# Feed-forward column chains in two halves beside other work, and a second product in 32 bits

### What is the reference?

```python
def plin(x, w, b):
    return expmap0(logmap0(x) @ w + b)
...
attn_out = plin(_from_heads(out_h), w_o, b_o)
attn_t = g_msa * logmap0(attn_out)
x = mobius_add(residual, expmap0(attn_t))
residual = x
xn = layer_norm(logmap0(x))
xm = expmap0(xn * (1 + sc_mlp) + sh_mlp)
ff = plin(plin(xm, w_f1, b_f1), w_f2, b_f2)      # 256 -> 1024 -> 256
ff_t = g_mlp * logmap0(ff)
return mobius_add(residual, expmap0(ff_t))
```

### Which lines change?

- The chain from the attention's result to the clamped input of the feed-forward is cut into steps (classes `FirstVector` and `FirstScalar`) and runs for two halves of 8 tiles. Tiles 0 to 7 (`half`) run in `attend`: beside batch 3, the last, and in its tail. Tiles 8 to 15 (`rest`) run in `feed_forward` beside batches 0 and 1.
- The chain behind the second product runs for tiles 0 to 7 beside batches 2 and 3, and for tiles 8 to 15 at the end.
- The second product takes its 32-bit operands as they are, in four passes. The split of `w_f2` and of the transposed hidden tiles is gone; ScalarE copies the transposed tile, and also the product's result, which VectorE did.
- The two weights of the feed-forward are loaded during attention into parts of `QKV` that are dead. The low part of `w_f1` is made by VectorE, not GpSimd.
- The result's transposes use four buffers in place of two. Semaphores are freed by `cleanup_on_exit`.

```diff
+class FirstVector:
+    def __init__(self, dve, r, columns, a, z):
+        self.c = lambda n: r.C[:, n, a:z]
...
+    def move(self, t):
+        r = self.r
+        self.dve.wait_ge(r.scaled, t + 1)
+        self.dve.scalar_tensor_tensor(r.X1(t), r.X[:, t, :], r.C[:, 4, t:t + 1], r.XU[:, t, :], ALU.mult, ALU.add).then_inc(r.moved, 1)
...
+class FirstScalar:
+    def length(self):
+        self.rsqrt(self.c(10), self.c(9), self.c(20))
+    def gained(self):
+        self.rsqrt(self.c(13), self.c(12), self.c(20))
+    def tangent(self):
+        self.arrive()
+        self.act.activation(self.c(15), self.c(14), ACT.Tanh).then_inc(self.r.cols_done, 1)
+        self.act.preload_act_table_set("natural_log_exp_and_others")
+    def scale(self, t):
+        r = self.r
+        if t == self.tiles[0]:
+            self.arrive()
+        self.act.activation(r.XU[:, t, :], r.XU[:, t, :], ACT.Copy, scale=r.C[:, 5, t:t + 1]).then_inc(r.scaled, 1)
...
 # attend, sync
+                sp.wait_ge(attn_turned, 2 * NT)
+                for n, w in enumerate((w_f1, w_f2)):
...
+                    sp.dma_start(raw, w.rearrange("(k p) n -> p k n", p=P)).then_inc(ff_in[n], 16)
 # attend, scalar, in the loop over a batch's 16 groups n
+                    if i == LAST and n == 0:
+                        half.length()
+                    if i == LAST and n == 2:
+                        half.gained()
+                    if i == LAST and n == 4:
+                        half.tangent()
+                    if i == LAST and 7 <= n < 11:
+                        half.scale(2 * n - 14)
+                        half.scale(2 * n - 13)
+                    if i == LAST and n == 13:
+                        half.norm()
+                    if i == LAST and n == 14:
+                        half.logs()
+                half.spread()
                 for j in range(NT):
                     square_o(B - 1, j)
                 rsqrt(HR[:], SSH[:], LT[:])
+                for t in range(4):
+                    half.square(t)
                 rsqrt(c(1), c(0), c(20))
+                for t in range(4, HALF):
+                    half.square(t)
+                half.clamp()
 # attend, vector
+                    if i == LAST and 8 <= n < 12:
+                        for t in (2 * n - 16, 2 * n - 15):
+                            half.move(t)
+                        for t in (2 * n - 16, 2 * n - 15):
+                            half.stats(t)
...
 # feed_forward, tensor
-                            for wp, hp in PRODUCTS:
-                                mm = pe.matmul(bank(j, 0, D), HTR[hp][:, j % 2, n * P:n * P + P], W2[wp][:, n, :],
-                                               start=(n == 0 and wp + hp == 0), stop=(n == 7), skip_group_check=True)
+                            mm = pe.matmul(bank(j, 0, D), HT[:, j % 2, n * P:n * P + P], W2[:, n, :], start=(n == 0), stop=(n == 7),
+                                           skip_group_check=True)
...
 # feed_forward, vector: batch i, place n beside its products
+                def beside(i, n):
+                    if i == 0:
+                        if n == 0:
+                            rest.ask_length()
+                        elif n == 2:
+                            rest.ask_gained()
+                        elif n == 3:
+                            rest.ask_tangent()
+                        elif n == 4:
+                            rest.ask_scale()
+                        elif n == 5:
+                            for t in range(HALF, HALF + 4):
+                                rest.move(t)
+                            for t in range(HALF, HALF + 4):
+                                rest.stats(t)
+                        elif n == 6:
...
+                            rest.ask_norm()
+                    elif i == 1:
...
+                    elif i == 2:
...
+                    else:
...
                     for j in range(NT - 1):
                         add_bias(j)
-                    for j in range(NT):
-                        dve.wait_ge(h_high, i * NT + j + 1)
-                        dve.tensor_tensor(HTR[1][:, j % 2, :], PS[:, 4:6, :].rearrange("p a b -> p (a b)"),
-                                          HTR[0][:, j % 2, :].bitcast(F32), ALU.subtract).then_inc(h_low, 1)
-                        if j == 0:
-                            add_bias(NT - 1)
-                        else:
-                            copy_out(j - 1)
-                    copy_out(NT - 1)
+                        beside(i, j)
+                    add_bias(NT - 1)
+                    for n in range(3, 7):
+                        beside(i, n)
+                ask_out(HALF, W)
...
```

More of the change, by code:

```diff
@@ new lines, in ask_logs, with series @@
+    def ask_logs():
+        newton(c(1), c(0), c(16))
+        link(dve.tensor_tensor(c(2), c(0), c(1), ALU.mult))
+        ask(dve.tensor_scalar(c(2), c(2), MAX_TANH, None, ALU.min))
+    def series():
+        link(dve.tensor_tensor(c(16), c(2), c(2), ALU.mult))
+        link(dve.tensor_scalar(c(17), c(16), 1.0 / 15, None, ALU.mult))
+        for odd in (13, 11, 9, 7, 5, 3):
+            link(dve.scalar_tensor_tensor(c(17), c(17), 1.0 / odd, c(16), ALU.add, ALU.mult))
+        link(dve.scalar_tensor_tensor(c(17), c(17), 1.0, c(2), ALU.add, ALU.mult))
+        link(dve.tensor_scalar(c(18), c(2), 0.25, None, ALU.is_lt))
@@ new lines, in factor, with norm_columns, add_factors, ask_tangent @@
+    def factor():
+        newton(c(6), c(5), c(16))
+        link(dve.tensor_tensor(c(18), c(17), c(6), ALU.mult))
+    return ask_norm, ask_logs, series, ask_spread, factor
+def norm_columns(dve, columns, c, BS, MV, meanwhile):
+    ask_norm, ask_logs, series, ask_spread, factor = norm_parts(dve, columns, c, BS, MV)
+    ask_norm()
+    meanwhile(0)
+    ask_logs()
+    series()
+    ask_spread()
+    meanwhile(1)
+    factor()
+def add_factors(dve, columns, c, first):
+    link, ask, answered, newton, clamp, count = columns
+    def ask_tangent():
+        newton(c(13), c(12), c(17))
+        ask(dve.tensor_tensor(c(14), c(12), c(13), ALU.mult))
+    def ask_scale():
+        answered()
+        link(dve.tensor_tensor(c(17), c(15), c(13), ALU.mult))
+        link(dve.tensor_tensor(c(18), c(17), c(17), ALU.mult))
+        link(dve.tensor_tensor(c(18), c(18), c(11), ALU.mult))
+        link(dve.tensor_tensor(c(19), c(17), c(16), ALU.mult))
+        link(dve.tensor_scalar(c(19), c(19), 2.0, 1.0, ALU.mult, ALU.add))
+        link(dve.tensor_tensor(c(2), c(19), c(18), ALU.add))
+        link(dve.tensor_tensor(c(3), c(22), c(18), ALU.mult))
+        link(dve.tensor_tensor(c(3), c(3), c(19), ALU.add))
+        link(dve.tensor_scalar(c(3), c(3), EPS, None, ALU.max))
+        link(dve.reciprocal(c(3), c(3)))
+        link(dve.tensor_tensor(c(4), c(2), c(3), ALU.mult))
+        link(dve.tensor_scalar(c(5), c(22), -1.0, 1.0, ALU.mult, ALU.add))
+        link(dve.tensor_tensor(c(5), c(5), c(3), ALU.mult))
+        if first:
+            link(dve.tensor_tensor(c(5), c(5), c(10), ALU.mult))
+        ask(dve.tensor_tensor(c(5), c(5), c(17), ALU.mult))
+    return ask_tangent, ask_scale
@@ L181, in norm_scalars @@
+@dataclass
+class Residual:
+    C: object
+    X: object
+    XU: object
+    X1: object
+    ada: object
+    BS: object
+    MV: object
+    junk: object
+    scaled: object
+    moved: object
+    counted: object
+    centred: object
+    u_ready: object
+    u_squared: object
+    u_clamped: object
+    dve_step: object
+    act_step: object
+    cols_ready: object
+    cols_done: object
 def norm_scalars(act, arrive, rsqrt, done, c):
@@ L848, in _ @@
                             dots(i - 1, j)
+                    if i == LAST and n == 0:
+                        dve.wait_ge(dotted, 2 * HALF)
+                        half.ask_length()
+                    if i == LAST and n == 2:
+                        half.ask_gained()
+                    if i == LAST and n == 4:
+                        half.ask_tangent()
+                    if i == LAST and n == 6:
+                        half.ask_scale()
+                    if i == LAST and 8 <= n < 12:
[3 more added lines that the diff above has]
+                            half.stats(t)
+                    if i == LAST and n == 12:
+                        half.ask_norm()
+                    if i == LAST and n == 14:
+                        half.ask_logs()
+                        half.series()
                 i = B - 1
                 copy_o(G // 4 - 1)
+                half.ask_spread()
                 for j in range(NT):
@@ L855, in _ @@
                 ask_heads(i)
+                half.factor()
+                for t in range(4):
+                    half.centre(t)
+                for t in range(4):
+                    half.modulate(t)
                 ask_rows()
+                for t in range(4, HALF):
+                    half.centre(t)
+                for t in range(4, HALF):
+                    half.modulate(t)
```

(183 more changed lines are left out.)

453 lines of the change are left out of this document (242 added, 211 removed).

### Where does the old version spend its time?

How to read it: one execution, slowest core, us unless ns; L and a number is a source line. 1 busy time by engine, 2 the same in 40 slices (tenths; PEclk the granted TensorE clock), 3 DMA queues, 4 the chain that set the end, 5 groups by cost and what they waited for, 6 DMA issues and landing times. The chain is left out here.

```text
span 2258.1 us, 77535 instructions
## 1 busy us (share of the span) xinstructions
PE 2053.8 (91%) x31937; PEld 1654.1 (73%) x31937; DVE 1572.1 (70%) x8502; ACT 833.3 (37%) x2939; POOL 9.3 (0%) x6
## 2 busy tenths in 40 slices
PE   6799924952999999999999999999899999999998
PEld 3423313851899999999999999999777777678887
DVE  5756476456788888888888888887565555665665
ACT  2386743444222222222222222222221221265664
POOL 0000010000000000000000000000000000000000
PEclk9899966985555555555555555555599999999999
DMA  2000010001000000000000000000100000021320
GB/s 101 8 1 1 1 49 1 1 0 52 8 13 13 8 13 13 13 9 13 13 13 8 13 13 8 9 4 4 40 1 1 0 1 1 1 66 47 107 80 38
DMA packets 25594, 44.57 MB, mean 20 GB/s; under 512 B 4244, under 2 KB 17172, under 8 KB 24984
## 3 DMA queue, kind: packets, MB, share of 16 engines
q1 hardware_dynamic: 25240, 39.62, 5.4%
HBM read 37.52 MB, written 2.10 MB: 18 GB/s over the span
## 5 line engine op out<-in xcount | busy, mean ns | idle before, releaser
L1351 PE MATMUL gate_sums<-reset_parts,u_parts 128*128 128x4 f16 x6144 | 280.2, 170 | 2.8 <-DVE reset_parts L1533 0.9
L1351 PE MATMUL gate_sums<-fresh_parts,u_parts 128*128 128x4 f16 x6144 | 279.6, 169 | 1.8 <-DVE fresh_parts L1547 0.4
L1351 PEld LDWEIGHTS gate_sums<-fresh_parts,u_parts 128*128 128x128 f16 x6144 | 236.7, 106 | 53.5 <-DVE fresh_parts L1547 1.3
L1331 PE MATMUL gate_sums<-x_parts,w_x_parts 128*128 128x64 bf16 x2304 | 267.6, 230 | 0.0
L1351 PEld LDWEIGHTS gate_sums<-reset_parts,u_parts 128*128 128x128 f16 x6144 | 237.8, 107 | 29.7 <-DVE reset_parts L1533 4.6
L1408 ACT ACTIVATE r_gate<-gate_sums 128x8 f32<-128x8 f32 x512 | 91.0, 178 | 442.6 <-PE gate_sums L1351 442.6
L1351 PE MATMUL gate_sums<-state_parts,u_parts 128*128 128x4 f16 x6144 | 252.5, 168 | 0.0
L1351 PE MATMUL gate_sums<-kept_parts,u_parts 128*128 128x4 f16 x6144 | 245.2, 168 | 0.0
L1351 PEld LDWEIGHTS gate_sums<-state_parts,u_parts 128*128 128x128 f16 x6144 | 220.7, 105 | 0.0
L1351 PEld LDWEIGHTS gate_sums<-kept_parts,u_parts 128*128 128x128 f16 x6144 | 202.9, 105 | 14.9
L1413 ACT ACTIVATE candidate<-gate_sums 128x8 f32<-128x8 f32 x512 | 91.0, 178 | 218.0 <-PE gate_sums L1351 218.0
(11 more groups left out here) (444 smaller groups left out, 3994.0 us busy)
## 6 DMA issues: line engine op xcount, KB each, us to landing
e_weights_raw<-in_l SPq DMA_DIRECT2D x16, 1024.0 KB, 7.5
next_weights<-in_l SPq DMA_DIRECT2D x28, 256.0 KB, 2.7
x_tokens<-in_x SPq DMA_DIRECT2D x1, 2048.0 KB, 12.1
ff_out<-in_l SPq DMA_DIRECT2D x2, 1024.0 KB, 6.3
next_raw<-in_l SPq DMA_DIRECT2D x2, 1024.0 KB, 7.2
out_t<-xt SPq DMA_DIRECT2D x2, 1024.0 KB, 3.9
w_ada_sb<-in_l SPq DMA_DIRECT2D x1, 1536.0 KB, 6.6
w_qkv_sb<-in_l SPq DMA_DIRECT2D x1, 768.0 KB, 13.5
```

The lines of the kernel that those rows point to most:

```text
L1331: pe.matmul(gate(half, g)[:, :, m, :], Wx[:, wp, k, w], XP[:, half, xp, k, :].rearrange("p (t b) -> p t b", b=B), start=False, stop=False, ...
L1351: mm = pe.matmul(out[:, m, :], U[:, u, k, w], parts[:, part, k, :], start=False, stop=last, skip_group_check=True)
```

### How fast was the old version?

| what | value |
|---|---|
| time, median of 3 runs | 2257.31 us (2255.86 to 2257.5) |
| profiled execution: its time / its span | 2259.86 us / 2258.1 us |
| PE (TensorE matmul) busy | 2053.8 us, 91% |
| PEld (weight load) busy | 1654.1 us, 73% |
| DVE (VectorE) busy | 1572.1 us, 70% |
| ACT (ScalarE) busy | 833.3 us, 37% |
| granted clock of TensorE, mean | 0.72 of full speed |

### What happened to the run time?

Change in run time: -1.3%.

The kernel after takes 2227.76 us (median of 4, 2226.86 to 2229.06), against 2256.59 us before, measured beside it: a ratio of 0.9873, with a 95% interval of 0.9856 to 0.9891. It is 29 us faster.

The account below looks back on a forecast made before the run. TensorE was taken to bound the feed-forward's products, idling for chains before and behind them. First chain net -31, second product +10, batch changes +12, last chain -18 sum to -27 us: 2230 us, 8 times in 10 between 2212 and 2247.

Parts of the forecast that it names:

- First chain: Ahead of the first hidden product: only block, scaling and weight split still waited for, 9 us instead of 54, 45 us saved.
- Attention's loop: Last attention batch: ScalarE takes some 8 us more work with 7.4 us idle beside its exponentials, 5 us lost.
- the strongest way to a slower time: In-order queues: VectorE and ScalarE waits hold TensorE some 10 us more at each of five places, 2280 us.
- Attention's tail: After attention's loop, where VectorE is already busy for 10.16 of 16.5 us: about 9 us more.
- The two terms of attention: Losses put on the last attention batch, 5 us, and on attention's tail, 9 us.
- the first chain's net: Ahead of the products, 45 us saved, less 5 and 9 us lost in attention: net gain 31 us.
- Second product in 32 bits: Feed-forward's second product: 128 32-bit products take up to 64 us against 48.69 us, 10 us put on the path.
- Batch changes: Three feed-forward batch changes: VectorE's column work must end before the next inputs are split, about 4 us each, 12 us.
- Last chain: Behind the last second product: 8 tiles left, passes halve, links and table loads remain, about 18 of 56 us saved.

### Why was the prediction right, and which steps of it were not?

The kernel got 29 us faster, 2227.76 us, where 27 us and 2230 us were predicted. The main cause is the one named: the chains of small column operations no longer stand before and behind the products with TensorE idle. From attention's last product to the first hidden product it was 63.2 us and is 15.2; from the last second product to the last copy it was 52.6 us and is 28.0. Putting a half of each back shows it: with the first chain of tiles 0 to 7 run ahead of the products the kernel took 2243.5 us, 15.7 more, and with the last chain run for all 16 tiles at the end 2238.28 us, 10.5 more. The first chain's other half, tiles 8 to 15 beside the products, was not put back, so its share is not shown by itself.

- **First chain, 45 us saved (9 us in place of 54 ahead of the products).** Near: 48.0 (15.2 in place of 63.2). Part of it is not the overlap. In the old chain four passes of VectorE took 9.28 us, where other groups of four took 1.67, while GpSimd made the weights' low parts; with these made by VectorE in the old kernel that stretch got 4.6 us shorter. The prediction did not see this.
- **Attention's loop, 5 us lost to ScalarE's added work.** Too small: 11.6. The work itself is near the 5 us: some 4.7, by the estimate below. What the sum lacked is the order of ScalarE's queue: five of its column operations waited 13.6 us for VectorE, with the exponentials behind them. The prediction named such waits as the strongest way to a slower time and put none of them into its sum. With these operations one group of scores later the waits were 1.6 us and the last batch 47.7 us in place of 54.2 (40.8 in the kernel before), so they are worth some 6.5 us; the kernel's time did not move beyond its noise (a ratio to the kernel before of 0.9877, against 0.9873). TensorE's clock, at 0.50 for 5 us of that batch, is not the cause: with the last chain run for all 16 tiles at the end, and attention as in the kernel after, it stayed at 1.00, the last batch took 52.0 us, and the loop was 11.2 us longer all the same. So the fall cost some 2.2 us of the last batch, of which another batch, with the clock higher than before, gave back 1.6. The estimate: 47.7 less 40.8 less 2.2 leaves 4.7 us for the added work. The idle time from which the 5 us were put together, 7.4 us, is only what stood just before exponentials from 255 us on; between 247 and 289 us, in the last batch's loop, ScalarE was idle for 9.0 us.
- **Attention's tail, 9 us lost.** It was 6.0. The two terms of attention, 14 us, came to 17.6, and the first chain's net to 30.4 where 31 was predicted.
- **Second product in 32 bits, 10 us on the path.** Right for the part alone: with only this changed the kernel before took 9.1 us longer, and TensorE's time for the product went from 48.69 to 57.24 us. In the changed kernel it costs nothing: with three part products again and the chains in halves the kernel took 2227.41 us, as TensorE then waits 13.7 us for the low parts from a fuller VectorE.
- **Batch changes, 4 us each, because VectorE's column work must end first.** The size of the whole stretch was near (22 predicted for product and changes together, 24.2 measured), but that is luck, for this mechanism failed. TensorE waited 7.7 us at the three changes, where the kernel before waited 2.6: 5.1 more and not 12, and at none of them for VectorE's column work. VectorE was done and waited itself, 2.64, 2.10 and 4.30 us, for the inputs that ScalarE and TensorE had to hand it. The timeline at the change from batch 0 to batch 1, of the kernel after (start, length, operation, and in brackets the idle time and who ended it):

```profile
373.19 0.17 DVE L154 TENSOR_SCALAR cols<-cols 128x8 f32<-128x8 f32 x1
373.66 0.38 ACT L1239 ACTIVATE ff_out<-ps_ff 128x256 f32<-128x256 f32 x1 [3.54 <-PE ps_ff L1212]
373.94 1.70 ACT L1281 ACTIVATE u_clamped<-xt,cols 128x256 f32<-128x256 f32 x4
374.50 0.83 PE L1176 MATMUL ps_ff<-ident,u_clamped 128*128 128x128 f32 x4 [0.87 <-ACT u_clamped L1281]
...
376.01 0.76 DVE L1504 TENSOR_TENSOR u_ff_t_low<-ps_ff,u_ff_t_high 128x256 fp32r<-128x256 f32 x2 [2.64 <-ACT u_ff_t_high L1287]
```

  ScalarE copies the batch's last product before it scales the next batch's inputs, so that it waits 3.54 us for that product, with the scaling behind it. In the kernel before VectorE made that copy, and the inputs were scaled while the last product still ran:

```profile
395.83 1.29 ACT L1041 ACTIVATE u_clamped<-xt,cols 128x256 f32<-128x256 f32 x3
...
400.05 0.60 PE L941 MATMUL ps_ff<-ident,u_clamped 128*128 128x128 f32 x4
```

  TensorE began with these transposes there without a pause. At the third change ScalarE was late with eight squares as well, and TensorE stood 2.29 us. After that change the clock was below full: 0.64 from 445.16 to 452.00 us. The term for these changes, 12 us, stands for what is 15.1 us beyond the product's own 9.1: 5.1 at the changes, 4.0 of waits for ScalarE's copies of the transposed hidden tiles, which the prediction had put at nothing, and 3.2 by which the same 192 hidden products took longer (50.8 us in place of 47.6), at a mean clock of 0.95 in place of 0.98. The rest was not divided. With the last chain run for all 16 tiles at the end the whole stretch is 5.7 us shorter.
- **Last chain, 18 us saved.** Too small: 24.6. Halving it gave 16.4 (with the chain run for all 16 tiles at the end of the changed kernel, the end took 44.4 us). The other 8.2 were saved in that run too, and so do not come from the halving; there VectorE's 7.1 us of waits for transposes were gone, with the result kept for all tiles and four buffers for transposes. The prediction had not counted this, and no run tries it alone.

The errors were of both signs, and the sum, -27, came near the measured -29 because they largely cancelled, which is in part luck: 8.8 us more was lost than thought in attention's loop and the products (6.6 and 2.2), and 12.6 us more was kept in the first chain, the tail and the end (3.0, 3.0 and 6.6).

### What carries over to other kernels?

A chain of small dependent operations is worth splitting by tiles and hiding beside a matmul stage, but count what it does to the queue of the engine that feeds that stage: an operation that waits for an answer holds everything behind it, and an engine freed by one part of a change may be what another part needs. Test each part alone and in the company of the others: the new product form cost 9.1 us alone and nothing beside the halves. When a copy is moved to another engine, look at what stood next in that engine's queue. And before a longer stretch is put down to a lower clock, look for another run of the same code in which the clock stayed up: here the loop of attention was as long there.

### What did the runs show of the hardware?

- Passes of VectorE with two tensors in SBUF stood still while GpSimd subtracted two tensors there: 9.28 us for four, against 1.67 without. Two of the four took 3.85 and 4.71 us in place of 0.48, and each ended 0.28 us behind the end of one of GpSimd's two subtractions (4.51 and 4.67 us). The Trainium skill, page "SBUF — State Buffer", section "SBUF: two separate sides", says that the two engines share a pair of ports under an exclusive lock, which an operation of VectorE with two SBUF inputs takes part in when the GpSimd operation reads SBUF; the trace agrees.
- A 32-bit product of 128x128 by 256 shows as two records, 0.45 us of TensorE for both (57.24 us over 128 with only the product changed, 57.78 in the kernel after), against 0.38 us for three part products (48.69 us over 128). The Trainium skill, page "FP8 and Floating Point Precision", section "TensorE Precision Notes", gives 32-bit operands four passes; four passes of 256 columns at 2.4 GHz, a column in each cycle, would be 0.43 us, an estimate from that page, and the records agree to some 0.02 us.
- TensorE's granted clock did not follow from the code alone. In the kernel after it fell to 0.50 within attention around a pause in which TensorE was still busy for 3.04 of 5 us, and TensorE was then busy without a break through the next 5 us at that level before the clock rose again. With the chain behind the second product run for all 16 tiles at the end, which leaves attention as it was, the same pause (busy for 3.04 and then 3.63 of 5 us) passed at 1.00. Between these two executions the last batch differs by 2.2 us.
